# Every split product of a gated graph network reads its moving operand, and writes PSUM, from the last column to the first

## The chip, the core and the metric

The kernel runs on one core of one Trainium2 chip. The metric is the device time of one execution in microseconds (us), the median of the runs. TensorE multiplies a stationary operand (128 partitions x 128 columns, loaded into the array) with a moving operand (128 partitions x up to 512 columns, streamed through it) and writes the result into PSUM. VectorE (DVE), ScalarE (ACT) and GpSimd (POOL) do the elementwise work, SyncE (SP) issues the DMAs.

## The reference

The input x has 16 graphs of 512 nodes with 256 features; one 512 x 512 matrix adj is shared by all. Each graph is layer-normalised and clipped at zero, then runs three steps of a gated update, and the result is added to x:

```
h = relu(layernorm(x))
three times:
    a  = adj @ h                            # in_mat and out_mat are both adj
    z  = sigmoid(W3 [a, a] + U3 h + b)
    r  = sigmoid(W4 [a, a] + U3 h + b)
    hv = tanh   (W5 [a, a] + U5 (r * h) + b)
    h  = (1 - z) * h + z * hv
out = x + h
```

Since both halves of [a, a] are the same, the kernel adds the two halves of each W once and works with 256 x 256 weights.

## The kernel before, in words

The products are wanted at the precision of float32 and run on operands of the type float32r, which TensorE streams in one pass. Each operand is therefore kept as two float32r parts, hi and lo, and each product is three matmuls that add up in one PSUM bank: hi times hi, stationary hi times moving lo, and stationary lo times moving hi. The function `products` (it begins at L364) does this: for each pair of a stationary part w and a moving part m it issues one matmul at L368. `linear` calls it for the weights, and `aggregate` for adj.

In a row of the trace such as `bank<-adjT_hi,hn_hi`, the first name behind the arrow is the moving operand and the second the stationary one. In `aggregate` the moving operand is a row block of the transposed adjacency (128 x 512) and the stationary one a 128 x 128 block of h. In `linear` the moving operand is a_hi, hf_hi, rh_hi or their lo parts (128 x 512: features on the partitions, nodes on the columns) and the stationary one a 128 x 128 block of a weight.

The work is cut into units, one step of one graph: 16 graphs x 3 steps = 48 units. Two graphs are in flight at a time, and their steps alternate, so that the elementwise work of one unit runs beside the matmuls of the next. A unit is 84 matmuls of 512 columns:

| part | call | matmuls |
|---|---|---|
| candidate's end of the unit before, U5 (r*h) | `candidate_end` | 12 |
| aggregate, adj @ h | `aggregate` | 24 |
| U3 h | `hidden_part` | 12 |
| W4 a, added onto U3 h | `linear("w4")` | 12 |
| W3 a | `linear("w3")` | 12 |
| W5 a | `linear("w5")` | 12 |

The order on every engine is written out by hand in a function `slot` per engine, with its waits on semaphores written in the same place. The PSUM banks are 512 float32 columns each: two for the aggregate and z, two for U3 h and r, two for the candidate, two for turned blocks.

Four pieces of TensorE's work don't go through `products`: the transposes (L381, L390, L425, L436), the aggregate of the very first unit (L464), and three small full-float32 matmuls of the last output (L399, L404, L412). In the very last unit the candidate's products run in halves of 256 columns (`last_candidate`), still through `products`.

Counted over the program, L368 issues 84 x 48 = 4032 matmul positions of 512 columns, less the 24 of the first aggregate, which L464 issues, less the 24 of the last candidate, which are issued as 48 of 256 columns: 3984 of 512 columns and 48 of 256.

Of the kernel before, what the change touches and what calls it, by code (L numbers as in the profile page):

```python
# [20 lines left out]
def gated_graph_network(nc, x, adj, w3_w, w3_b, u3_w, u3_b, w4_w, w4_b, w5_w, w5_b, u5_w, u5_b, out):  # L21
# [6 lines left out]
    with ctx:  # L28
# [334 lines left out]
        def _(pe):  # L363
            def products(dst, terms, start=True, stop=True, onto=False):  # L364

                passes = [ab for wh, wl, mh, ml in terms for ab in ((wh, mh), (wh, ml), (wl, mh))]
                for i, (w, m) in enumerate(passes):
                    last = pe.matmul(dst[:, :], w, m, start=start and i == 0, stop=stop and i == len(passes) - 1,  # L368
                                     skip_group_check=onto)
                return last  # L370

            def linear(name, dst, c, src_hi, src_lo, cols=slice(0, N), blocks=range(C), **flags):

                return products(dst, [(wT_hi[name][:, i, c * P:(c + 1) * P], wT_lo[name][:, i, c * P:(c + 1) * P],
                                       src_hi[:, i, cols], src_lo[:, i, cols]) for i in blocks], **flags)
# [104 lines left out]
            def aggregate(p, j, first):  # L480
                s = j % SETS
                if first:
                    aggregate_first()
                    return
                if j < SETS:
                    pe.wait_ge(first_hi, graph(p, s))
                    pe.wait_ge(first_lo, graph(p, s))
                else:
                    pe.wait_ge(hn_hi_ready, later(p, j))
                    pe.wait_ge(hn_lo_ready, later(p, j))  # L490
                pe.wait_ge(z_summed, unit(*before(p, j)))
                for c in range(C):
                    cols = slice(c * P, (c + 1) * P)
                    for m in range(M):
                        done = products(agg_z[c], [(hn_hi[s][:, m, cols], hn_lo[s][:, m, cols],
                                                    adjT_hi[:, m, :], adjT_lo[:, m, :])],
                                        start=m == 0, stop=m == M - 1)
                    done.then_inc(agg_done, 1)
# [463 lines left out]
```

## Time and profile before

| | us |
|---|---|
| median of 3 runs (933.57 to 933.75) | 933.59 |
| the profiled execution's own time | 933.43 |
| its span, first to last instruction | 931.6 |
| PE busy in the span | 926.9 |
| PEld busy (weight loads, beside PE) | 769.8 |
| DVE busy | 704.5 |
| ACT busy | 493.1 |

A busy time is the union of an engine's instructions. Matmuls are pipelined: the next one starts before the last one's drain has ended, so the duration of one (389 ns) is longer than the distance from one start to the next, and only the latter is what a matmul costs in a row of them.

### The profile page before, as it was taken

The page shows a single profiled execution, that of the slowest core. Times are in us where ns is not written, and L with a number is a line of the kernel's source. Part 1 is how long each engine was busy: PE and PEld are TensorE (multiplying, and loading weights), DVE is VectorE, ACT ScalarE, POOL GpSimd, SP SyncE. Part 2 cuts the span into 40 slices and gives each one's busy share as a digit, 9 for nine tenths or more (in the row PEclk, how much of TensorE's full clock was granted, in tenths as well). Part 3 has the DMA queues.
Part 4 walks back from the last instruction along what each step waited for, and adds up shares of the span by engine and source line. Part 5 has one row for each costly group of instructions (what it writes and reads, how often), then busy time and mean ns, then how long its engine had stood idle before and what let it go on. Part 6 is the DMA issues. An engine that isn't in the chain of part 4 may idle for free.

```text
span 931.6 us, 12028 instructions
## 1 busy us (share of the span) xinstructions
PE 926.9 (99%) x4139; PEld 769.8 (83%) x4139; DVE 704.5 (76%) x1245; ACT 493.1 (53%) x814; POOL 24.2 (3%) x29
## 2 busy tenths in 40 slices
PE   9999999999999999999999999999999999999998
PEld 8888888888888888888888888888888888888887
DVE  6878877678777787778877688766887579875765
ACT  5555455555654455555554455555554555555543
POOL 3000000000000000000000000000000000000000
PEclk9999999999999999999999999999999999999999
DMA  6221332213322233232232323323233222331112
GB/s 226 91 91 50 124 143 91 90 68 132 116 90 99 79 115 113 90 113 88 92 135 80 122 72 105 131 76 112 90 113 128 75 90 90 122 127 67 46 46 91
DMA packets 55519, 93.55 MB, mean 100 GB/s; under 512 B 7248, under 2 KB 40528, under 8 KB 55376
## 3 DMA queue, kind: packets, MB, share of 16 engines
q1 hardware_dynamic: 55504, 93.35, 28.0%
q8 instruction: 9, 0.15, 0.1%
q14 instruction: 6, 0.05, 0.0%
HBM read 44.05 MB, written 40.89 MB: 91 GB/s over the span
## 4 chain that ended last, share of the span: by engine, by line
PE 99%; DMA 1%; DVE 0%; SPq 0%; issue 0%
PE bank L368 98%; PE bank L464 1%; DMA adj_rows<-in_adj 1%; PE bank L425 0%; PE bank L436 0%; PE bank L381 0%; PE bank L390 0%; PE bank L412 0%; PE bank L404 0%; PE bank L399 0%; DVE x_out L828 0%; SPq L226 0%
## 5 line engine op out<-in xcount | busy, mean ns | idle before, releaser
L893 DVE TENSOR_TENSOR rh<-r_buf,hf 128x512 f32<-128x512 f32 x96 | 65.7, 691 | 131.7 <-ACT r_buf L648 131.7
L368 PE MATMUL bank<-adjT_hi,hn_hi 128*128 128x512 f32 x376 | 146.3, 389 | 0.0
L368 PE MATMUL bank<-adjT_lo,hn_hi 128*128 128x512 f32 x376 | 146.3, 389 | 0.0
L368 PE MATMUL bank<-adjT_hi,hn_lo 128*128 128x512 f32 x376 | 146.3, 389 | 0.0
L672 ACT ACTIVATE cand<-bank,gate_bias 128x512 f32<-128x512 f32 x94 | 64.9, 690 | 98.3 <-PE bank L368 98.3
L571 ACT ACTIVATE a_hi<-bank 128x512 fp32r<-128x512 f32 x96 | 56.8, 592 | 109.9 <-PE bank L368 108.9
L648 ACT ACTIVATE r_buf<-bank,gate_bias 128x512 f32<-128x512 f32 x96 | 66.2, 690 | 68.7 <-PE bank L368 68.7
L707 DVE TENSOR_TENSOR a_lo<-bank,a_hi 128x512 fp32r<-128x512 f32 x96 | 65.5, 683 | 43.3 <-ACT a_hi L571 43.3
L571 ACT ACTIVATE u_kept<-bank 128x512 f32<-128x512 f32 x96 | 57.5, 599 | 72.9 <-PE bank L368 72.9
L835 DVE TENSOR_TENSOR cand<-z_buf,cand 128x512 f32<-128x512 f32 x94 | 62.9, 670 | 26.9 <-ACT cand L672 26.9
L368 PEld LDWEIGHTS bank<-adjT_hi,hn_lo 128*128 128x128 f32 x376 | 70.6, 188 | 14.7
L368 PEld LDWEIGHTS bank<-adjT_lo,hn_hi 128*128 128x128 f32 x376 | 70.6, 188 | 14.6
L368 PEld LDWEIGHTS bank<-adjT_hi,hn_hi 128*128 128x128 f32 x376 | 70.6, 188 | 14.6
L368 PE MATMUL bank<-rh_hi,u5T_lo 128*128 128x512 f32 (+1 forms) x196 | 75.4, 385 | 0.0
L368 PE MATMUL bank<-a_lo,w5T_hi 128*128 128x512 f32 (+1 forms) x196 | 75.4, 385 | 0.0
L368 PE MATMUL bank<-a_hi,w5T_lo 128*128 128x512 f32 (+1 forms) x196 | 75.4, 385 | 0.0
L368 PE MATMUL bank<-rh_hi,u5T_hi 128*128 128x512 f32 (+1 forms) x196 | 75.4, 385 | 0.0
L368 PE MATMUL bank<-rh_lo,u5T_hi 128*128 128x512 f32 (+1 forms) x196 | 75.4, 385 | 0.0
L368 PE MATMUL bank<-a_hi,w5T_hi 128*128 128x512 f32 (+1 forms) x196 | 75.4, 385 | 0.0
L368 PE MATMUL bank<-hf_hi,u3T_hi 128*128 128x512 f32 x192 | 74.8, 390 | 0.0
L368 PE MATMUL bank<-a_hi,w3T_hi 128*128 128x512 f32 x192 | 74.8, 390 | 0.0
L368 PE MATMUL bank<-a_hi,w4T_hi 128*128 128x512 f32 x192 | 74.8, 389 | 0.0
(115 smaller groups left out, 1869.8 us busy)
## 6 DMA issues: line engine op xcount, KB each, us to landing
h_bounce<-h_blocks SPq DMA_DIRECT2D x47, 512.0 KB, 2.6
h_nodes<-h_bounce SPq DMA_DIRECT2D x188, 128.0 KB, 2.8
x_in<-in_x SPq DMA_DIRECT2D x16, 512.0 KB, 4.4
x_out<-x_in SPq DMA_DIRECT2D x16, 512.0 KB, 2.9
f_bounce<-f_blocks SPq DMA_DIRECT2D x15, 512.0 KB, 2.6
f_feats<-f_bounce SPq DMA_DIRECT2D x60, 128.0 KB, 2.8
out<-x_out SPq DMA_DIRECT2D x14, 512.0 KB, 2.7
w_rows<-in_L_gnn_w_w SPq DMA_DIRECT2D x3, 512.0 KB, 8.1
```

Of the source, the lines that this page charges most:

```text
L368: last = pe.matmul(dst[:, :], w, m, start=start and i == 0, stop=stop and i == len(passes) - 1, skip_group_check=onto)
L464: done = pe.matmul(agg_z[c][:, :], hn[0][:, m, c * P:(c + 1) * P], adjT[:, m, :], start=m == 0 and hn is hn_hi and adjT is adjT_hi, stop=last)
L571: return act.activation(dst, src, ACT.Copy)
L648: act.activation(r_buf[:, c, :], u_r[c][:, :], ACT.Sigmoid, bias=gate_bias[:, 0, c:c + 1]).then_inc(r_ready, 1)
L672: act.activation(cand[:, c, :], cand_ps[c][:, :], ACT.Tanh, bias=gate_bias[:, 2, c:c + 1]).then_inc(cand_ready, 1)
L707: return dve.tensor_tensor(dst, src, f32(hi), ALU.subtract)
L835: dve.tensor_tensor(cand[:, c, :], z_buf[:, c, :], cand[:, c, :], ALU.mult).then_inc(zc_ready, 1)
L893: dve.tensor_tensor(rh[:, c, :], r_buf[:, c, :], hf[s][:, c, :], ALU.mult).then_inc(rh_ready, 1)
```

## The change

In `products` each matmul gets its moving operand and its destination as views with a step of -1 over the columns. The instruction starts at the last column and goes down to the first, on both sides alike, so that each result column lands in the place where it stood before. The stationary operand, the flags, the order, the semaphores and the number of instructions are the same. The transposes, the first aggregate (L464) and the full-float32 matmuls of the tail (L399, L404, L412) keep their ascending order.

```
-                    last = pe.matmul(dst[:, :], w, m, start=start and i == 0, stop=stop and i == len(passes) - 1,
+                    last = pe.matmul(dst[:, ::-1], w, m[:, ::-1], start=start and i == 0, stop=stop and i == len(passes) - 1,
                                      skip_group_check=onto)
```

In the program the moving operand of a 512-column product then has the pattern offset 511, step -1, 512 elements, and the destination the same; before it was offset 0, step 1, 512 elements. No instruction moves on any engine: TensorE has the same 1054 rows in the written-out program in the same order, VectorE 248, ScalarE 156, GpSimd 24 and SyncE 76.

## Rows read from the trace of the kernel before

**Rows 1.** The page: span, busy times with shares, busy tenths, granted clock

```profile
span 931.6 us, 12028 instructions
PE 926.9 (99%) x4139; PEld 769.8 (83%) x4139; DVE 704.5 (76%) x1245; ACT 493.1 (53%) x814; POOL 24.2 (3%) x29
PEclk9999999999999999999999999999999999999999
```

**Rows 2.** The page: the chain that ended last, by engine

```profile
PE 99%; DMA 1%; DVE 0%; SPq 0%; issue 0%
```

**Rows 3.** The waits: waiter <- releaser: us in total, times, longest us

```profile
PE bank L550 <- POOL ident L331: 1.5, 1, 1.5
...
DVE rh L893 <- ACT r_buf L648: 131.7, 80, 3.5
ACT a_hi L571 <- PE bank L368: 108.9, 62, 2.1
ACT cand L672 <- PE bank L368: 98.3, 93, 2.0
```

**Rows 4.** Groups of TensorE's instructions, shapes apart: busy us, mean ns, idle

```profile
L368 PE MATMUL bank<-adjT_hi,hn_hi 128*128 128x512 f32 x376 | 146.3, 389 | 0.0
...
L368 PE MATMUL bank<-hf_hi,u3T_hi 128*128 128x512 f32 x192 | 74.8, 390 | 0.0
...
L368 PE MATMUL bank<-rh_hi,u5T_hi 128*128 128x512 f32 x188 | 73.1, 389 | 0.0
...
L368 PE MATMUL bank<-rh_hi,u5T_hi 128*128 128x256 f32 x8 | 2.3, 283 | 0.0
...
L368 PEld LDWEIGHTS bank<-adjT_lo,hn_hi 128*128 128x128 f32 x376 | 70.6, 188 | 14.6
```

**Rows 5.** The chain in order of time: start us, us, what

```profile
23.00 903.41 PE bank L368 x4008
...
926.63 0.43 PE bank L399 x2
```

**Rows 6.** The timeline, 300 to 303 us, TensorE: start us, us, instruction

```profile
299.65 0.39 PE L368 MATMUL bank<-adjT_hi,hn_hi 128*128 128x512 f32 x1
299.88 0.39 PE L368 MATMUL bank<-adjT_lo,hn_hi 128*128 128x512 f32 x1
...
302.83 0.39 PE L368 MATMUL bank<-adjT_hi,hn_lo 128*128 128x512 f32 x1
```

**Rows 7.** The timeline, 923 to 927 us: the last products, of 256 columns

```profile
923.73 0.28 PE L368 MATMUL bank<-rh_hi,u5T_hi 128*128 128x256 f32 x1
...
926.12 0.28 PE L368 MATMUL bank<-rh_hi,u5T_lo 128*128 128x256 f32 x1
```

**Rows 8.** Transposes of adj_rows and w_rows: duration ns min/median/max, starts, shapes

```profile
L425 PEld LDWEIGHTS bank<-ident,adj_rows x16: 196/212/218, 6.7 to 9.3; 128*128 128x128 f32 x16
...
L436 PEld LDWEIGHTS bank<-ident,w_rows x12: 138/140/142, 15.3 to 19.4; 128*128 128x128 f32 x12
```

**Rows 9.** Stretches: us, PE, PEld, DVE, ACT, POOL busy (x), PEclk, DMA share, GB/s

```profile
100.00:300.00 200.00, 200.00 (x884) 165.68 (x883) 152.02 (x259) 107.39 (x177) 3.51 (x3) 1.00 0.29 103
...
500.00:700.00 200.00, 200.00 (x884) 165.65 (x883) 156.77 (x280) 106.78 (x176) 4.77 (x4) 1.00 0.27 97
```

## The prediction, made before the change was run

> **What bounds the kernel now.** I read four views, in this order. First the page's busy times with the clock: TensorE is busy 926.9 of 931.6 us, the next engine, VectorE, 704.5, and the granted clock stands at its highest digit in all forty slices [rows 1], at 1.00 of the 2.4 GHz level in the stretches [rows 9]. A busy PE is not yet PE at its peak, so the chain of waits comes next: 99% of it is PE [rows 2]. Third, the waits: TensorE's one wait in the whole execution is 1.5 us for the identity at the very start, while ScalarE and VectorE wait for TensorE, or for each other, hundreds of times; VectorE's r*h alone stands idle 131.7 us [rows 3]. So no other engine or transfer is on the path, and the path is a row of 4008 products from 23.00 us, 903.41 us long [rows 5]. Fourth, I ask what one product costs there. The groups say 389 ns each [rows 4], but this is the way through the array with its drain. The cost is the distance between starts. Of the 4008, 48 have 256 columns; the last 21 of these start between 923.73 and 926.12 us, so 20 distances are 2.39 us, 119.5 ns each [rows 7]. The other 3960 take (903.41 - 48 x 0.1195) / 3960 = 226.7 ns each, and the 15 starts of [rows 6] agree (3.18 us / 14 = 227 ns).
>
> These two sizes split the cost: (226.7 - 119.5) / 256 = 0.419 ns per column, which is one column per period of 2.4 GHz (0.417 ns), and about 226.7 - 213.3 = 13.4 ns that don't depend on the number of columns. All that the change touches is in one of these two terms. The weight load, 188 ns [rows 4], fits inside the 226.7 ns and is not touched.
>
> **The change part by part.** It removes, adds and moves no instruction, no wait and no DMA; the order is the same on every engine. What it edits is the address pattern of 3984 products with 512 columns and 48 with 256, together 3984 x 512 + 48 x 256 = 2,052,096 streamed columns. They cost 2,052,096 x 0.417 = 856 us for the columns and 4032 x 13.4 = 54 us for the fixed part, of 931.6.
>
> Edit one, the moving operand read downwards. Each column of a partition is four bytes, and the step of one element only turns its sign; the same bytes are read, each once, neighbours still after neighbours. The trace has no descending read of TensorE. Its nearest row is a read where neighbours are not used: adj_rows is loaded as a stationary operand with a step of four elements, and that load takes 212 ns against 140 ns for w_rows with a step of one [rows 8], 72 / 128 = 0.56 ns per column dearer. Upper bound, then, if a downward step is treated like a far one: 0.56 ns on each of the 2,052,096 columns, 1154 us. Lower bound: nothing per column, since 0.417 ns is already one column per period of the highest granted clock, and no faster stream stands in the trace. I take nothing, because the bytes next to each other are still used one after the other, which is what the far step lacks.
>
> Edit two, PSUM written downwards. At one column per 0.417 ns four bytes are added into each partition. If the hardware takes neighbours as pairs to keep this pace, it may or may not recognise a pair that comes in falling order. Nearest row for a stream that needs two periods per column: the full-float32 matmuls of x_in, 256 columns, 0.43 us for two, 0.215 us each, 0.84 ns per column [rows 5], against 0.417. Bounds: nothing, and 0.42 ns on each of the 2,052,096 columns. I take nothing here too, but with much less confidence: a pair stays a pair in either order, yet no row shows a descending write.
>
> The 13.4 ns: the start of a product at another address, or the turn from one bank's end to its start, could change this part. One period of the lower level (1.2 GHz, 0.83 ns) on each of 4032 products is 3.4 us; the whole part doubled or gone is 54 us up or down. Two products in a row write the same bank in the same order before and after, so I take no change.
>
> Cover: the two edits sit on the bound engine with nothing beside them to hide a loss. Each nanosecond per product is 4.0 us of the total. A gain, on the other hand, would first be had in full, as VectorE has 227 us and ScalarE 439 us free in the span [rows 1], though VectorE's waits on r_buf inside a unit [rows 3] would turn into TensorE waits at some point.
>
> The sum against the profiled execution: 933.43 (931.6 of span and 1.8 around it) + 0 + 0 + 0. This execution lies 0.16 under the median of 933.59, so I give 933.6.
>
> **A rule that speaks against this.** The trace's stream now keeps 0.419 ns per column with ascending, contiguous writes [rows 5, 7], and shows no other kind of write. The Trainium skill, page "PSUM — Partial Sum Buffer", section "Specifications (TRN2)", says that PSUM's lines hold eight bytes and that any non-contiguous access pattern slows matmuls significantly; "Advanced Engine Details and Errata", section "PSUM Cachelines", says every two consecutive elements should be contiguous for best throughput. Read strictly, a step of -1 is not contiguous and by that rule the time is that of the first rival below; read by what lies in a line, columns 511 and 510 share one, and by it nothing changes. No run here decides between the two readings.
>
> **The rivals.** Half pace. The place is every write of L368: pairs are recognised only in rising order, each column takes two periods. It decides as soon as the rule holds at all, since nothing hides it. For it: 0.417 ns per column leaves no room for a second access, and the full-float32 row shows that TensorE's stream can be bound at 0.84 ns. Against it: a pair is the same eight bytes in both orders. Price: 2,052,096 x 0.417 = 855 us, 933.6 + 855 = 1789 us; a product would start every 440 ns. If the fixed 13.4 ns disappears under the slower stream, it is 54 less, 1735; if it doubles, 1843. The other engines would only wait longer, and the clock would stay, as TensorE is never idle.
>
> Every column a line of its own on the read side. For it: the 212 against 140 ns [rows 8]. Against it: that row has a step of four elements and no neighbour in use. Price 1154 us, 2088 us in all, a product every 790 ns.
>
> The fixed part grows: one period of 1.2 GHz per product makes 937 us, the part doubled 988 us. Nothing in the trace speaks for it but that such a part exists.
>
> The fixed part shrinks: one period less makes 930.2 us, the whole part gone 880 us. Equally without a row, and the waits of VectorE and ScalarE would give some back.
>
> That the change does nothing because the pattern is turned back to ascending when the program is built is excluded: the pattern in the program has offset 511 and step -1. TensorE could still normalise it, which would give the forecast's time.
>
> **How the numbers follow.** No change 0.49: every term is zero, 933.6, with its own range 931.7 to 935.5, since about 0.2% (1.9 us) is what a measurement of this kernel can tell from no change. Half pace 0.31. Lines on the read side, or another cost past half pace, 0.07. Fixed part grows 0.08. Fixed part shrinks 0.05. So faster 0.05, same 0.49, slower 0.46. The likeliest is no change, 933.6. The range has to reach the half pace case, or more than 2 in 10 is left out: from 931 to 1843. It leaves out 0.05 below and 0.07 above. I know that this is a case of two values, near 934 and near 1789, with almost nothing between.
>
> **What the profile of the changed kernel would show.** The timeline of TensorE: starts 227 ns apart if I am right, 440 ns for half pace, 790 ns for lines of their own, 228 or 226 ns for one period on the fixed part. The products of 256 columns in the tail tell columns from fixed part: 119.5 ns if nothing changed, 226 ns at half pace, and an equal number of nanoseconds more on 512 and on 256 columns if only the fixed part moved. The mean duration of a product stays at 389 ns or grows by the same amount as the distance. The aggregate of the first unit (L464) keeps its order and its pace in either case, so it is the control. Under half pace the share of PE stays at 99%, DVE falls to about 704.5 / 1787 = 39%, and all waits of ScalarE and VectorE on PE grow. The forecast is wrong if the distance in the steady rows is not 227 ns within half a nanosecond, or if TensorE gets a wait that it has not now.

## The result and the profile after

The changed kernel takes 959.85 us (median of 4 runs, 959.8 to 960.06) against 933.60: 26.3 us more, a ratio of 1.0282 with an interval of 1.0269 to 1.0294. The prediction gave 933.6 us as the likeliest; the result lies in its range only because that reached to 1843 for half the pace. That is the luck of a wide range; the mechanism that the forecast rested on missed.

The page after, in the lines that answer to [rows 1] and [rows 2]:

```profile
span 958.0 us, 12028 instructions
PE 953.3 (100%) x4139; PEld 770.7 (80%) x4139; DVE 706.1 (74%) x1245; ACT 492.2 (51%) x814; POOL 24.3 (3%) x29
...
PEclk9999999999999999999999999999999999999999
...
PE 99%; DMA 1%; DVE 0%; SPq 0%; issue 0%
```

The counts are the same, the granted clock is as high as before, the path is still TensorE alone. VectorE's and ScalarE's busy times moved by 1.6 and 0.9 us; PE's grew by 26.4, as much as the span. The chain in order of time, beside [rows 5]:

```profile
9.74 2.75 PE bank L464 x12
...
16.15 2.81 PE bank L368 x12
...
23.07 929.69 PE bank L368 x4008
...
952.98 0.43 PE bank L399 x2
```

The row of 4008 products is 929.69 - 903.41 = 26.28 us longer, which is all of it but 0.1 us; most of that lies in the two rows of 12 products ahead of it. The product of x_in, which the change does not touch, takes its 0.43 us as before, and the first 12 products of L464, the prediction's control, take 2.75 us as they did before:

```profile
9.75 2.75 PE bank L464 x12
```

Then the distances, which the prediction named as the test. The timeline of TensorE, first the steady rows that answer to [rows 6], then the last products of 256 columns, as [rows 7]:

```profile
307.81 0.40 PE L368 MATMUL bank<-adjT_hi,hn_hi 128*128 128x512 f32 x1
308.05 0.40 PE L368 MATMUL bank<-adjT_lo,hn_hi 128*128 128x512 f32 x1
...
311.78 0.40 PE L368 MATMUL bank<-hf_hi,u3T_lo 128*128 128x512 f32 x1
...
949.75 0.28 PE L368 MATMUL bank<-rh_hi,u5T_hi 128*128 128x256 f32 x1
...
952.48 0.28 PE L368 MATMUL bank<-rh_hi,u5T_lo 128*128 128x256 f32 x1
```

From 307.81 to 311.78 lie 17 distances, 233.5 ns each; from 949.75 to 952.48 lie 23, 118.7 ns each. With the latter, the long row gives (929.69 - 48 x 0.1187) / 3960 = 233.3 ns for a product of 512 columns, where it was 226.7. So 512 columns cost 6.7 ns more, sixteen periods of the granted 2.4 GHz, and 256 columns cost 0.8 ns less. 3960 x 6.65 = 26.3 us. The mean duration grew with the distance, from 389 to 397 or 398 ns:

```profile
L368 PE MATMUL bank<-adjT_lo,hn_hi 128*128 128x512 f32 x376 | 149.4, 397 | 0.0
...
L368 PE MATMUL bank<-rh_hi,u5T_hi 128*128 128x256 f32 x8 | 2.3, 282 | 0.0
...
L368 PEld LDWEIGHTS bank<-adjT_hi,hn_hi 128*128 128x128 f32 x376 | 70.7, 188 | 17.0
```

The weight load still takes 188 ns. None of the rivals looks like this: half pace would be 440 ns, and a part that is the same for every size would show at 256 columns too.

### The profile page after: what moved, and what is told of

It is laid out like the page before. It is cut to its first block, busy times and chain, and to the rows that moved or that the text cites. A ratio compares the mean times of both kernels' runs of the same rounds, so it can differ in the third digit from the quotient of the medians.

```text
span 958.0 us, 12028 instructions
## 1 busy us (share of the span) xinstructions
PE 953.3 (100%) x4139; PEld 770.7 (80%) x4139; DVE 706.1 (74%) x1245; ACT 492.2 (51%) x814; POOL 24.3 (3%) x29
## 4 chain that ended last, share of the span: by engine, by line
PE 99%; DMA 1%; DVE 0%; SPq 0%; issue 0%
PE bank L368 98%; PE bank L464 1%; DMA adj_rows<-in_adj 1%; PE bank L425 0%; PE bank L436 0%; PE bank L381 0%; PE bank L390 0%; PE bank L412 0%; PE bank L404 0%; PE bank L399 0%; DVE x_out L828 0%; SPq L226 0%
## 5 line engine op out<-in xcount | busy, mean ns | idle before, releaser
L368 PE MATMUL bank<-adjT_lo,hn_hi 128*128 128x512 f32 x376 | 149.4, 397 | 0.0
L368 PE MATMUL bank<-adjT_hi,hn_lo 128*128 128x512 f32 x376 | 149.4, 397 | 0.0
L368 PE MATMUL bank<-adjT_hi,hn_hi 128*128 128x512 f32 x376 | 149.4, 397 | 0.0
```

The lines of the kernel that those rows point to most:

```text
L368: last = pe.matmul(dst[:, ::-1], w, m[:, ::-1], start=start and i == 0, stop=stop and i == len(passes) - 1, skip_group_check=onto)
```

## The experiments

**Which of the two edits.** One kernel with the read turned, one with the write turned. Each leaves the columns of every product mirrored, which the rest of the work does not mind in time.

```
-  last = pe.matmul(dst[:, :], w, m, ...
+  last = pe.matmul(dst[:, :], w, m[:, ::-1], ...      # read_only
+  last = pe.matmul(dst[:, ::-1], w, m, ...            # write_only
```

Expected of the first: 

> Only the moving operand is read from the last column to the first; PSUM is written in ascending order, so the columns of every product come out mirrored and the output is not the reference's. The changed kernel's products start 233.3 ns apart against 226.7 before, 6.7 ns more on each. If the read carries this (theory R): 233.3 ns and 959.9 us. If the write carries it (theory W): 226.7 ns and 933.6 us. If a product pays only where both go down, or a part on each side: between them, about 230 ns and 947 us.

Expected of the second: 

> Only PSUM is written from the last column to the first; the moving operand is read in ascending order, so the columns come out mirrored. Theory R (read): 226.7 ns from start to start and 933.6 us. Theory W (write): 233.3 ns and 959.9 us. Shares on both sides: about 230 ns and 947 us.

Measured: 959.99 us with the read turned (ratio 1.0284, 1.0266 to 1.0301) and 933.56 with the write turned (1.0000, 0.999 to 1.001). The long row of the chain, of the kernel with the read turned:

```profile
23.11 929.69 PE bank L368 x4008
```

and of the kernel with the write turned:

```profile
23.05 903.41 PE bank L368 x4008
```

To the hundredth the first is the changed kernel's row and the second that of before. The whole price is in the read, and a descending write of PSUM is free.

**Size, and whether other engines are needed.** The kernel before, with blocks of 48 matmuls behind its last output, when nothing else runs. In the chain each block is one piece, so its length over 48 is the distance. A block that is read upwards behind one that is read downwards is some 0.3 or 0.4 ns high by this, as its first products still run slower (more on this below).

```
+  for k in range(48):
+      d, w, m = bank[2 + (k // 12) % 2], <a 128 x 128 block of hn_hi>, adjT_hi[:, k % M, :]
+      pe.matmul(d[:, :], w, m[:, ::-1], ...)          # one such loop for each pattern
```

Expected: 

> The kernel before, with 17 blocks of 48 matmuls behind its last output, on the same operands (float32r, adjT_hi moving, hn_hi stationary) while all other engines are quiet: 512, 384, 256 and 128 columns up and down, read alone or write alone down at 512, the upper half down, halves, pairs and fours of columns in other orders, and a read with a step of two. The output is the same. Theory F (fixed price per product whatever its size): down is 6.7 ns above up at every size, 120 -> 126.7 ns at 256. Theory L (only the long products): 6.7 ns at 512 and about nothing at 256 (as the tail of the changed kernel, 118.7 ns against 119.5), and 384 says where it begins. Theory N (the descending stream collides with the other engines' accesses): at 512 down costs 226.7 ns here too, as they are quiet. If read or write down alone tells R from W, it must agree with the two whole kernels.

The chain in order of time, with in this order: 512 up, the first block (L572), 512 columns down on both sides (L575), read alone down (L578), write alone down (L581), 384 up and down (L584, L587), 256 up and down (L590, L593), pairs of columns from the last to the first (L608), and 512 up again (L620):

```profile
929.09 11.20 PE bank L572 x48
940.28 11.20 PE bank L575 x48
951.49 11.20 PE bank L578 x48
962.69 10.89 PE bank L581 x48
973.59 8.34 PE bank L584 x48
981.93 8.54 PE bank L587 x48
990.46 5.75 PE bank L590 x48
996.22 5.68 PE bank L593 x48
...
1029.50 11.20 PE bank L608 x48
...
1074.15 10.89 PE bank L620 x48
```

The first block has the length of a downward one by accident. It stands behind an idle stretch, and is 0.31 us longer than the last one, which has the same pattern and no idle time before it. By the trace's own stamps its first ten distances are 0.15 us too long together and the rest are 226.7 ns; the remaining 0.16 us are there because this piece of the chain counts the first product's whole duration (389 ns) and not its distance. The last block is the fair one.

It says that 512 columns take 226.9 ns up, against 233.3 down, with VectorE, ScalarE and the DMAs quiet; so the theory of a collision with other engines falls. At 384 columns it is 173.8 against 177.9, 4.1 ns more, at 256 119.8 against 118.3, 1.5 less. Theory F (fixed) falls with it. The write alone down stays at 226.9 here too. This probe also read every second column, 256 of them over the same 2 KB of a partition, and it cost 230.0 ns, nearly as much as all 512: the first sign that the bytes which the stream spans count.

**The sizes between.** The same, with eleven sizes.

Expected: 

> The kernel before, with 22 blocks of 48 quiet matmuls behind it: 512 down to 192 columns in steps of 32, each with the moving operand read up and then down (PSUM always up). The first probe gave 226.9 / 233.3 ns at 512, 173.8 / 177.9 at 384, 119.8 / 118.3 at 256, 110.6 / 111.7 at 128. Theory P (a slower pace downwards, one period of 1.2 GHz in 32): down = N/2 x 33/32 + 16 periods, so the extra is 6.7 ns at 512, 5.8 at 448, 5.0 at 384, 4.2 at 320 and 3.3 at 256, which the first probe already contradicts at 256. Theory S (a step: the price is there above a size and not below): one size between 256 and 384 at which the extra jumps by 4 to 5 ns. Theory O (the start of a product overlaps with the weight load of the next, and the two limits take turns): the extra falls evenly from 6.7 ns at 512 through zero near 280 columns.

| columns | 480 | 448 | 416 | 384 | 352 | 320 | 288 | 256 | 224 |
|---|---|---|---|---|---|---|---|---|---|
| up, ns | 216.7 | 202.7 | 188.3 | 173.8 | 160.2 | 146.7 | 131.7 | 119.8 | 111.5 |
| down, ns | 220.2 | 206.7 | 191.0 | 177.9 | 162.3 | 146.7 | 133.3 | 118.3 | 111.7 |
| more, ns | 3.5 | 4.0 | 2.7 | 4.1 | 2.1 | 0.0 | 1.6 | -1.5 | 0.2 |

(The block of 512 upwards stood first and holds the run-in, 232.9, so it tells nothing.) The two blocks of 320 columns, up and down:

```profile
1042.55 7.04 PE bank L608 x48
1049.59 7.04 PE bank L611 x48
```

The price falls with the size, unevenly, and is gone near 320 columns (1.6 ns at 288, a gain of 1.5 at 256). That is no step (theory S) and no constant pace (theory P); theory O has the right outline, but not the teeth. I can't tell from these what the reader does; at 224 columns and below (224, 192 and 128 were run) both directions stand at a floor of some 111 ns.

**Part of the change alone.** `products` got a direction, and only the aggregate passes -1.

Expected: 

> Only the 1128 products of the aggregate (adjT moving) read and write downwards, the 2856 of 512 columns in linear go up; the output is the reference's. If the price is 6.7 ns on each product of 512 columns whatever it reads (theory R, per product): 1128 x 6.67 = 7.5 us, 933.6 + 7.5 = 941.1 us. If it hangs on which tile is read, or on products of the other kind before and after: another part of the 26.3 us, 933.6 or 960 at the ends.

Measured: 942.0 us, ratio 1.0090 (1.0073 to 1.0107). I had expected 941.1, and the row of the chain tells where the rest is:

```profile
23.10 911.87 PE bank L368 x4008
```

8.46 us more, where 1128 x 6.67 ns are 7.52. The remaining 0.94 us, spread over 47 aggregates, are 20 ns each. The timeline where an aggregate ends (the last downward product starts at 305.60) shows them:

```profile
305.60 0.40 PE L368 MATMUL bank<-adjT_hi,hn_lo 128*128 128x512 f32 x1
...
306.53 0.39 PE L368 MATMUL bank<-hf_hi,u3T_hi 128*128 128x512 f32 x1
...
308.57 0.39 PE L368 MATMUL bank<-a_hi,w4T_hi 128*128 128x512 f32 x1
```

From 305.60 to 306.53 are four distances, 232.5 ns on average; from 306.53 to 308.57 nine of 226.7. The trace's stamps, in whole nanoseconds, tell the four apart, and all 47 aggregates look alike: the last downward product takes 233 ns, the two upward ones behind it 238 and 232, the third 227. Those two are 16.6 ns over the upward pace. The other 3.3 ns lie where an aggregate begins. So two upward products still run slower after the cause is gone. Apart from these edges the price on the adjT tiles is the 6.7 ns that the mean over all tiles gave.

**Forms of the read.** Blocks and runs, narrower stationary operands, other types, again in quiet blocks.

Expected: 

> The kernel before, with 21 blocks of 48 (or 24) quiet matmuls behind it, 512 columns unless named, PSUM up unless named. Blocks of 8, 16, 32, 64, 128 and 256 columns read from the last block to the first, up within each: if a falling address anywhere costs a fixed 6.7 ns per product (theory D), all give 233.3 ns; if the reader fetches ahead in some chunk (theory C), the cost goes away at a chunk of that many columns. Two and four rising runs with gaps: 226.9 if only falling counts, 233.3 if any pattern of more than one run pays. Stationary operands of 64 and 32 columns: if the price hangs on the weight load beside it (theory O), up and down come together at 32 columns; if not, they stay 6.7 ns apart. Down and up in turns: half the price, 230.1, or all of it where a change of direction is the price. Full float32, and bfloat16 tiles made for this block, up and down: if it is bytes that count, bfloat16 at 512 columns (1 KB) behaves as 256 float32r columns, about no extra; if columns count, 6.7 ns. bfloat16 with a read step of 2, and with a PSUM write step of 2 over 256 columns against 256 contiguous: a strict rule on PSUM's contiguity would show there as about double.

The chain in order of time: blocks of 16, 32, 64 and 128 columns from the last block to the first (L580, L583, L586, L589), four rising runs with gaps (L598); full float32 up and down (L619, L622); bfloat16 up and down (L625, L628), bfloat16 with PSUM written at a step of 2 over 256 columns (L634), and 256 contiguous (L637):

```profile
941.51 11.21 PE bank L580 x48
952.72 11.16 PE bank L583 x48
963.87 10.93 PE bank L586 x48
974.80 10.88 PE bank L589 x48
...
1007.44 10.88 PE bank L598 x48
...
1085.13 20.60 PE bank L619 x48
1105.74 20.60 PE bank L622 x48
1126.34 10.36 PE bank L625 x48
1136.69 10.36 PE bank L628 x48
...
1157.90 10.36 PE bank L634 x48
1168.26 5.24 PE bank L637 x48
```

(The first block of this run, blocks of 8 columns, holds the run-in and is left aside.) Blocks of 16 columns pay in full (233.5), of 32 nearly (232.5), of 64 one nanosecond (227.7), of 128 nothing (226.7). Theory D falls: a falling jump now and then is free, and so is a pattern of four runs. Full float32 and bfloat16 cost the same in either direction. A product in bfloat16 takes 215.8 ns. For full float32 the loop issues 24 products and the trace shows 48 rows, two for each product, 429.2 ns apart, so a product takes 858 ns. Both read falling addresses too, but fewer bytes in the same time: full float32 spans its 2 KB of each partition no faster than in 429 ns, bfloat16 1 KB in 216, float32r 2 KB in 227. Stationary operands of 64 and 32 columns gave neither outcome that had been foreseen for theory O: the gap shrank from 6.7 ns to 3.1 and 1.8, but because up rose to 230.2 and 231.5, while down stayed at 233.3. The weight load itself fell from 188 ns to 135 and 108. A shorter load thus does not take the price off the downward read, and why up slows is open. Up and down in turns gave 230.2, half the price.

The last two rows are the other half of the change. PSUM written at a step of 2 takes 215.8 ns for 256 columns against 109.2 contiguous, twice as long. The Trainium skill's rule ("PSUM — Partial Sum Buffer", section "Specifications (TRN2)": any non-contiguous pattern slows matmuls significantly) agrees with the trace for a step of 2. A step of -1, where two neighbouring columns still fill eight bytes, runs at full pace (933.56 us in the whole kernel), and there the measurement decides against the strict reading.

**Type or bytes, inside or across.** A last probe.

Expected: 

> The kernel before, with 24 blocks of quiet matmuls behind it. Runs of 4, 8, 16, 32, 64 and 128 columns, each read downwards, the runs in rising order: if the order inside a 16-byte piece is what costs (theory I), all give 233.3 ns, that of 4 columns too; if it is that the addresses fall over a longer stretch (theory J), 4 columns gives 226.7 and the price comes in with length. Blocks of 2 and 4 columns from the last to the first: 233.3, as in the first probe. 480 columns at an offset of one: up as at an aligned start (216.7) unless alignment counts, down 220.2. bfloat16, down at a step of 2 (the bytes of a float32r stream): about 232 if the price comes from the bytes that the stream spans in its time (theory B: up at step 2 took 225.8, up and down at step 1 both 215.8), 225.8 if it belongs to the type float32r. Steps of 4 in bfloat16 over 256 columns (2 KB again): near 226 up. float32r at a step of 2 over 256 columns, up 230, down 233 by theory B. PSUM written at steps of 2 and -2 over 256 columns: 215.8 each, twice the 109.2 of contiguous columns, and at -1 over 512 columns in bfloat16 215.8, no extra: the direction of the write is free, its step is not.

The chain in order of time: the runs of 4, 8, 16, 32 and 64 columns, each read downwards and in rising order (L580 to L592), blocks of 4 and of 2 columns from last to first (L598, L601); bfloat16 over 256 columns at a step of 4 and of -4 (L631, L634):

```profile
935.71 10.88 PE bank L580 x48
946.59 11.18 PE bank L583 x48
957.77 12.80 PE bank L586 x48
970.57 11.36 PE bank L589 x48
981.93 11.20 PE bank L592 x48
...
1004.33 11.20 PE bank L598 x48
1015.53 11.20 PE bank L601 x48
...
1123.36 10.88 PE bank L631 x48
1134.24 11.20 PE bank L634 x48
```

Runs of 4 columns, 16 bytes, read downwards inside: 226.7 ns, no price, so theory I falls. Blocks of 4 from last to first, upwards inside: 233.3, the full price. So order inside 16 bytes is free, and it begins to cost when the columns fall over 32 bytes (runs of 8). Runs of 8 take 232.9, and runs of 16 columns take 266.7, far more than a whole product read downwards, which no theory of mine had. And the type is not the cause: bfloat16 at a step of 4 spans the same 2 KB with half the columns, and takes 226.7 up and 233.3 down, the two numbers of float32r. (At a step of 2, from the starts of its blocks, 226.0 and 231.3.) float32r at a step of 2, 256 columns over 2 KB, goes from 230.0 to 233.3. 480 columns that begin one column off a 16-byte boundary take 219.8 up and 222.1 down, against 218.3 up from an aligned start, so alignment adds little. PSUM at steps of 2 and -2 cost 215.8 ns each. Theory B stands as far as it goes: the price belongs to a read that spans 2 KB of a partition in some 227 ns, whatever the type and the number of columns, and that goes through its 16-byte pieces in falling order. It is not the whole of the matter. Blocks of 32 columns rise in seven of eight steps from piece to piece and pay nearly all of the 6.7 ns, runs of 16 pay 40 ns, and 320 columns at nearly the same bytes per ns pay nothing. How the reader works inside stays open.

**Back into the whole kernel.** Three orders in which the columns fall in other ways, each on both sides, so that the output is the reference's:

```
+  def by_128(t):  return t.rearrange("p (a b) -> p a b", b=128)[:, ::-1, :]   # blocks128
+  def in_runs(t): return t.rearrange("p (a b) -> p a b", b=4)[:, :, ::-1]     # runs4; b=16 in runs16
-  last = pe.matmul(dst[:, :], w, m, ...
+  last = pe.matmul(in_runs(dst), w, in_runs(m), ...
```

Expected of blocks of 128: 

> Every product reads its moving operand and writes PSUM in four blocks of 128 columns, the last block first, and upwards inside each block; the output is the reference's. In the quiet probe such a read kept 226.7 ns at 512 columns, blocks of 64 columns 227.7, of 32 columns 232.5. If what costs is many falling jumps in a short stretch (theory J), this kernel takes the time of the kernel before, 933.6 us. If a product that ends at a lower address than it began, or a two-dimensional pattern, costs something among the other engines' work: up to 959.9 us.

Expected of runs of 4: 

> Every product reads and writes in 128 runs of 4 columns (16 bytes), each run downwards, the runs in rising order; the output is the reference's. By the quiet probe (226.7 ns at 512 columns, as upwards) the whole kernel takes 933.6 us: every column has a falling neighbour in three of four places, and nothing is paid. If any falling step in the read costs, as theory I has it: 959.9 us or more.

Expected of runs of 16: 

> Every product reads and writes in 32 runs of 16 columns (64 bytes), each run downwards, the runs in rising order; the output is the reference's. The quiet probe gave 266.7 ns, 40.0 over upwards, more than a product read downwards as a whole. If the probe carries over: 3984 x 40.0 = 159 us more and some for the 48 of 256 columns, about 1093 us. If that number was one of the probe's place or of its quiet: 960 us, as downwards as a whole.

Measured: 933.57 us (ratio 0.9999, 0.9990 to 1.0008), 933.58 (1.0000, 0.9991 to 1.0010) and 1093.48 (1.1712, 1.1693 to 1.1732), where about 1093 was expected. The row of the chain with runs of 4:

```profile
23.12 903.41 PE bank L371 x4008
```

and with runs of 16:

```profile
24.20 1062.39 PE bank L371 x4008
```

The last is 158.98 us longer than before. The 48 products of 256 columns take 133.3 ns in its timeline instead of 119.5, 0.7 us together; the rest is 40.0 ns on each of 3960 products, as the quiet probe had said. The distance measured in quiet blocks carries over into the kernel, since nothing there but TensorE sets the time. No form of the read went below 226.7 ns at 512 columns, so none of the forms tried promises to beat the kernel before.

## Why the prediction was right or wrong, point by point

**The bound** was read rightly. TensorE's one row of products set the time before and after, the term per product goes straight into the total, and nothing hides it: 3960 x 6.65 ns is all of the difference but 0.1 us.

**Edit two, PSUM downwards: taken at nothing, measured at nothing.** 933.56 us with it alone. The lower confidence was misplaced; the doubt that deserved it was on the other edit. The half pace rival, with 0.31 the largest bet after no change, fell here. One of its two supports was a row misread: L399 issues one product of x_in, which the trace shows as two rows, so 0.43 us is the price of one product of 256 columns, 1.68 ns per column, and not of two at 0.84.

**Edit one, the read downwards: this step failed.** The prediction took nothing "because the bytes next to each other are still used one after the other". Bytes next to each other in falling order are free inside 16 bytes, as the runs of 4 show, but the falling order of the pieces costs: 233.3 ns instead of 226.7 for 512 columns, with the read alone turned. By the sign that the prediction itself named, a distance more than half a nanosecond off 227, its forecast was wrong. In the prediction's own terms the size is 6.7 / 512 = 0.013 ns per column, between its bounds of 0 and 0.56 and very near the lower one; and it is no constant, as at 256 columns it is nothing. The nearest row, the strided load of adj_rows, was the wrong kind: it leaves out neighbours, and this change does not. The rival built on it also names a wrong distance: 0.56 ns on 512 columns puts the starts 226.7 + 288 = 515 ns apart, which is what its 1154 us are made of, and not 790.

**The 13.4 ns that don't depend on the number of columns: taken as unchanged.** For 512 columns it reads as if this part had grown to 20.0 ns, and the rival "the fixed part grows" covered such a total (937 to 988). But the test that the prediction itself set, the same nanoseconds on 256 columns, came out at -0.8, so it is no fixed price either: the cost lies in neither of the two terms as they were defined. The split itself holds roughly for upward reads. Less 0.417 ns per column, the part is 13.4 ns at 512 columns, 13.8 at 384 and 13.1 at 256, with 16.7 at 480. What the name hides is where it comes from. In bfloat16 it is 2.5 ns at 512 columns and at 256, and with the bytes of the read spread over 2 KB it is 12.7 (226.0 ns). So some 10 of the 13.4 ns go with the four bytes that a column spans, and not with the start of a product as such. That falling order hurts because the read is already slowed by its bytes is a reading that fits these numbers; no run shows it.

**The chances.** No change had 0.49 and slower 0.46, and slower came. "Almost nothing between" 934 and 1789 was wrong: the result lies there. The clock, the order, the 188 ns of the weight load and L464's pace as a control stayed as said. PE stayed the only engine on the path.

## What to carry to other kernels

Where one engine's stream is the bound, ask how near each of its feeds is to its limit before pricing a change of pattern at nothing: compare the distance between starts with that of a form that moves fewer bytes, and not only with another size. Here the two differ by 10.9 ns (226.7 and 215.8), and the form with fewer bytes does not mind the order. Read a float32r moving operand of more than 320 columns upwards, or in blocks of 128 columns or more that rise inside; order inside 16 bytes, and the direction in which PSUM is written, are free. And a distance taken from a block of 48 quiet matmuls predicted a whole kernel to 0.1%, so a pattern is better measured than argued.

## What was not expected of the hardware

- A float32r stream of 512 columns costs 226.7 ns and a bfloat16 one 215.8; bfloat16 at a step of 4 over the same 2 KB with only 256 columns costs 226.7 as well.
- Runs of 16 columns (64 bytes), each read downwards, cost 266.7 ns; runs of 8 cost 232.9, of 32 236.7 and of 64 233.3. Why 16 is the worst stays open.
- After a downward product two upward ones still take longer (238 and 232 ns), and the first block of each probe shows a run-in over its first ten distances, 0.15 us in all (one of the reasons why the mean of such a block of 48 reads 232.9 or 233.3 ns). What holds the rhythm was not found.
- With a stationary operand of 64 or 32 columns an upward product takes 230.2 and 231.5 ns, more than the 226.7 with 128. At 256 columns downwards is 1.5 ns faster than upwards. Neither has an explanation in these runs.
- A product in full float32 stands in the trace as two rows: 24 issued, 48 shown, 858 ns each at 512 columns.
